# A graph network on one core: six instead of five columns of edge records per group sorted by one-hot matmuls

## The diff under test

One constant goes from 5 to 6. All else follows from it: 126 instead of 105 columns are sorted by matmuls, 266 instead of 287 are scattered, and each of the 20 groups makes 54 instead of 45 weighted rows and as many matmuls, and one more one-hot row each of place and tile.

```diff
-SORT = 5
+SORT = 6
 SORTED = SORT * (G - 8 + 1)
 SCATTERED = T - SORTED
 VALUES = 9
```

## What the kernel has to compute

```python
edge_index = jnp.stack([src, dst])
h = jnp.maximum(_layernorm(x, axis=-1), 0.0)
x = x + _L0_gnn_ref(h, ..., edge_index)               # two graph convolutions: uses the table of counts
h = jnp.maximum(_layernorm(x, axis=-1), 0.0)
x = x + _L1_gnn_ref(h, edge_index, edge_attr_2, ...)  # edge layer: uses the ordered records
h = jnp.maximum(_layernorm(x, axis=-1), 0.0)
x = x + _L2_gnn_ref(h, src, dst, ...)                 # three attention layers
h = jnp.maximum(_layernorm(x, axis=-1), 0.0)
x = x + _L3_gnn_ref(h, edge_index, ...)               # one more attention layer
```

## The kernel as it stood

| | |
|---|---|
| median of 3 runs | 4095.4 us (4094.83 to 4098.56) |
| profiled execution, its own time | 4093.25 us |
| its span | 4091.5 us |
| busy: VectorE, TensorE, ScalarE, GpSimd | 81%, 71%, 66%, 32% |
| counting with sorting | about 300 to 905 us of the span |
| convolutions | about 951 to 1245 us |
| one add to the table on GpSimd in the loop | 1.54 to 1.56 us, 0.30 us before the next |
| one scattered column on GpSimd | 0.96 us, 0.30 us before the next |

### Profiler output for the unedited kernel

The page is one execution under the profiler, slowest core; times in us unless marked ns, Lnnn a source line. Parts: engine busy times, 40 slices in busy tenths (PEclk is TensorE's granted clock), DMA queues, the critical chain, the costliest instruction groups (busy, mean ns, idle before and its releaser), DMA issues. The chain is left out here.

```text
span 4091.5 us, 76426 instructions
## 1 busy us (share of the span) xinstructions
PE 2891.5 (71%) x28223; PEld 2502.4 (61%) x28223; DVE 3307.3 (81%) x5850; ACT 2714.4 (66%) x5607; POOL 1327.9 (32%) x1111
## 2 busy tenths in 40 slices
PE   1215454538971666564699986999969999769997
PEld 0113232325641444344699986999959999669997
DVE  4996767656533888875999977999959999699998
ACT  1226767652123555543899976999949999589997
POOL 1777888877776777740000000000000000000000
PEclk9997676768985666766899997999969999789999
DMA  8222232227732222221021220222111212102122
GB/s 304 30 28 38 28 37 28 19 9 175 180 76 56 54 54 55 53 32 43 13 77 48 63 70 9 60 71 64 37 43 48 62 59 63 47 9 81 48 63 65
DMA packets 327282, 245.41 MB, mean 60 GB/s; under 512 B 83464, under 2 KB 315146, under 8 KB 325898
## 3 DMA queue, kind: packets, MB, share of 16 engines
q1 hardware_dynamic: 243412, 187.18, 15.6%
q0 software_dynamic: 78944, 29.73, 7.6%
q10 hardware_dynamic: 4566, 23.91, 1.5%
HBM read 212.41 MB, written 28.32 MB: 59 GB/s over the span
## 5 line engine op out<-in xcount | busy, mean ns | idle before, releaser
L451 POOL DMA_INDIRECT table<-adj_value,adj_cell x392 | 622.8, 1589 | 218.2 <-issue 145.1
L751 DVE TENSOR_SCALAR_CACHE_REDUCE adj_same<-adj_rows,adj_key 128x1792 bf16<-128x1792 f32 (+1 forms) x392 | 457.7, 1209 | 142.1 <-PE adj_ps_c L524 81.7
L524 PE MATMUL adj_ps_c<-adj_pair,adj_same 128*128 128x2 bf16 x2940 | 130.5, 165 | 488.7 <-DVE adj_same L751 178.4
L1134 POOL DMA_INDIRECT l_row<-node_rows,l_rec x416 | 419.4, 1008 | 134.2 <-issue 126.4
L524 PEld LDWEIGHTS adj_ps_c<-adj_pair,adj_same 128*128 128x128 bf16 x2940 | 125.2, 103 | 542.0 <-issue 516.1
L1668 PE MATMUL g3a_ps<-g_parts,g3a_pos 128*128 128x195 bf16 x2500 | 428.2, 248 | 38.0 <-DVE g3a_side L1774 36.8
L1668 PE MATMUL g0a_ps<-g_parts,g0a_pos 128*128 128x195 bf16 x2500 | 428.9, 248 | 36.5 <-DVE g0a_side L1774 35.1
L1668 PE MATMUL g2a_ps<-g_parts,g2a_pos 128*128 128x195 bf16 x2500 | 427.9, 248 | 37.5 <-DVE g2a_side L1774 35.9
L1668 PE MATMUL g1a_ps<-g_parts,g1a_pos 128*128 128x195 bf16 x2500 | 427.6, 248 | 35.9 <-DVE g1a_side L1774 34.3
L1147 PE MATMUL l_ps<-l_value,l_hot 128*128 128x260 f32 x832 | 329.5, 555 | 163.3 <-DVE l_acc L1315 90.0
L1670 PE MATMUL g0a_ps<-g_parts,g0a_side 128*128 128x195 bf16 x2500 | 428.7, 248 | 0.0
(11 more groups left out here) (425 smaller groups left out, 7188.9 us busy)
## 6 DMA issues: line engine op xcount, KB each, us to landing
gcn_cols<-table SPq DMA_DIRECT2D x24, 1600.0 KB
g_cols<-table SPq DMA_DIRECT2D x32, 1024.0 KB, 5.5
adj_rows<-key_rows SPq DMA_DIRECT2D x28, 896.0 KB
table<-zeros ACTq DMA_DIRECT2D x8, 2512.5 KB, 27.0
g_cols<-table SPq DMA_DIRECT2D x16, 1152.0 KB, 5.8
g_cols<-table SPq DMA_DIRECT2D x24, 768.0 KB, 4.7
g_er<-er_rows SPq DMA_DIRECT2D x64, 256.0 KB, 3.5
g_cols<-table SPq DMA_DIRECT2D x12, 864.0 KB, 5.1
```

The source lines that it names most:

```text
L451: pool.indirect_dma_start(out=table.rearrange("(w o) -> w o", o=1), out_offset=bass.IndirectOffsetOnAxis(cell[:, u, k:k + 1], 0), in_=valu ...
L524: last = pe.matmul(ps[u][:, 2 * k:2 * k + 2], same[:, r * GT + k, :], equal, start=(j == 0 and k == 0), stop=False, skip_group_check=True)
L751: dve.tensor_scalar(same[:, r * GT + j:(r + 1) * GT, :].rearrange("p k q -> p (k q)"), rows[:, u, j * P:GT * P], key[:, bass.ds(n * GT + j ...
L1134: pool.indirect_dma_start(out=row[:, u, k, :], out_offset=None, in_=node_rows, in_offset=bass.IndirectOffsetOnAxis(rec[:, j, 0:1].bitcast( ...
```

## Expected

The prediction took ScalarE's weighing followed by TensorE's turn, some 29 us, to bound the counting loop once lengthened, starving GpSimd. Kernel before, loop loss and scattering saving: 4095 + 90 - 26 = 4159 us, 8 in 10 between 4143 and 4174.

## Timing with the edit

New time over old: 1.0128, so slower.

With six columns per group the kernel takes 4148.75 us (median of 4 runs, 4141.32 to 4149.67) against 4095.11 us before (median of 4 runs, 4093.52 to 4098.56): ratio 1.0128, 95% interval 1.0112 to 1.0144, 53.6 us slower. The forecast was 4159 us, 4143 to 4174. The profiled execution took 4141.32 us, the fastest of the four, with a span of 4139.5 us; before it was 4091.5.

What follows compares the result with a forecast made beforehand.

Steps and rivals of the forecast that it cites:

- about 3 us of earlier work in hand: Counting loop: GpSimd runs only about 3 us behind its ready cells, so 3 us come off the loop's loss.
- a second chain: Counting loop: ScalarE's weighing and TensorE's turn do not overlap, together some 29 us, about as long as GpSimd's 28.6 us.
- 2.65 us of weighing: Counting loop, ScalarE: six columns add nine weighted rows at 0.294 us each, 2.65 us a turn.
- 1.6 us of matmuls: Counting loop, TensorE: nine more matmuls at 0.17 us each, 1.6 us a turn.
- 0.2 us on VectorE: Counting loop, VectorE: added one-hot rows cost about 0.2 us a turn, on the second chain.
- the loop's total: Counting loop and last sorting batch: about 87 to 92 us lost, entered as 90 in the net.
- a last batch: Sorting after the counting loop: lengthens by the same 4.4 us and may add up to that.
- Twenty turns at 4.4: Counting loop: 4.4 us more in each of twenty turns, 89 us before the 3 us in hand.
- The saving: Convolutions: GpSimd sets the stage's end by 31 us, so 21 columns less to scatter take off 26.5 us in full.
- 63.5 of the forecast: End of the convolutions: net delay of 63.5 us, from 90 us lost in the loop and 26.5 us saved in scattering.

## Afterwards

### Why the direction and the mechanism held, and which terms were too large

The main cause of the 53.6 us: a turn of the counting loop got 4.24 us longer (from 29.04 to 33.28 us, mean of 19 turns), because weighing on ScalarE and the turn of TensorE run one behind the other. GpSimd, which had about 3 us of earlier work in hand, then waited for ScalarE's values in each of the 20 sorting groups. That cost 85.2 us at the loop's end; 26.5 us came back at the end of the convolutions.

The prediction said that a second chain as long as GpSimd's own work bounds the loop, although GpSimd stood still for only 0.30 us between its DMAs (0.54 us at most in the trace before, from 400 to 870 us). Right: with exactly the same work, but with the sorting matmuls put behind the counts of each turn, so that TensorE's counts no longer wait for the weighted rows, the kernel took 4060.06 us, 0.9924 of the time before (0.9907 to 0.9940). So the added work is a loss only in the order in which the counts wait for the weighted rows.

The Trainium skill, Perfetto Trace Analysis, section "Identifying the Most-Contended Engine", takes occupancy, the time an engine is busy, as the way to the bottleneck. In this loop that is GpSimd before and after (busy 472 us of 570, then 484 us of 655), which has as many adds and scatters in the loop as before; the loop got longer all the same, so the measurement decides for the chain. The Trainium skill, Perfetto Trace Analysis, section "Optimization Strategy", has one look for the gaps on the engine that is being optimised and for what ends them. In the trace of the change GpSimd's gaps, 82.2 us in 20 waits, end with ScalarE's copy of the values; one step further back, TensorE's gap of up to 18.4 us a turn ends with ScalarE's last weighted row. Before the change GpSimd had no such gap, while TensorE's, 15.45 us in one turn, was already there.

The prediction's terms of a turn were 2.65 us of weighing, 1.6 us of matmuls and 0.2 us on VectorE. With one column's weighing taken away from the change (its records are then left out) the turn fell by 2.58 us and the kernel to 4096.64 us; with one column's matmuls taken away instead the turn fell by 1.68 us and the kernel to 4109.11 us. Both terms were sized right, and the two add up to the 4.24 us to 0.02, which leaves nothing for VectorE's 0.2; that term was not tried by itself. The weighted rows follow one another at 15.87 / 54 = 0.294 us, for 128 elements per partition. The Trainium skill, VectorE: DVE Perf Modes, section "The TRN2 errata — SBUF-src ops pay a fixed extra latency per instruction", gives 224 cycles and one per element at 1.2 GHz for ScalarE from SBUF to SBUF, 293 ns as an estimate; the trace agrees with 294 ns.

What was too large is the loop's total, taken as 90 us out of 87 to 92. It measured 85.2. The prediction's own terms, 89 us less 3 in hand and up to 4.4 more for a last batch, give 86 to 90.4 and not 87 to 92. Twenty turns at 4.4 were 89 us; the cells of the last group came 85.9 us later (5.4 us by the first sorting group's copy of its values, then 19 turns of 4.24). And the prediction let the last batch of sorting, behind the loop, add up to 4.4 us. It added nothing: the copy of the sorted records started at 987.59 and their store to DRAM was issued at 989.51, while GpSimd was still busy with its last scatter until 989.64, and the next stage began at 995.25, 5.6 us behind GpSimd as before (904.41 and 910.02). GpSimd's end, not the batch's, sets the end of the stage. What GpSimd had in hand, from the start of ScalarE's copy to its first add in the last group, was 2.95 us before and 0.95 us in the change, so 2 instead of 3 us came off; the first add behind the wait then took 2.94 us instead of 1.61, which gave 1.3 of it back: 85.9 - 2.0 + 1.3 = 85.2 us.

The saving was forecast as 21 x 1.26 = 26.5 us in full. Right: the trace of the change gives 26.5, and the kernel before with 21 columns fewer scattered (left out) and nothing else changed took 4065.07 against 4092.72 us, 27.7 less. That it came in full rests on GpSimd's margin of 31.7 us in the convolutions; 5.5 us of it are left.

85.2 - 26.5 = 58.7 us at the end of the convolutions, against 63.5 of the forecast; the edge layer began 57.0 us later, since its load followed GpSimd's last scatter by 7.6 instead of 9.3 us. These are figures of the traced execution, the fastest of the four. The medians, 53.6 us apart, belong to executions without a trace, so where the remaining 3 us lie is not shown; the stages behind that load, which the change doesn't touch, differ between executions by more than that (2831 to 2848 us to the end in the six traces), and why they do is not settled.

### What to carry to other kernels

An engine that shows no waits can still have no slack: compare when its input is ready with when it takes it, at the start and the end of the loop, before giving "idle" engines more work. If an engine's turn begins with a wait for another engine's last result, the two times add, and idle time on both is no room. Work that has no reader in the same turn belongs behind the step that others wait for; here that order turned 53.6 us lost into 32.7 us won, most of it the scattering saved (27.7 us by itself).

### What was not expected of the hardware

GpSimd's first indirect add after a wait for its values is often slower than those behind it. From GpSimd's timeline of the change:

```profile
893.40 0.17 ACT L597 CAST adj_value<-adj_ps_c 128x14 f16<-128x14 f32 x1 [10.53 <-DVE adj_cell L658]
```

```profile
894.35 2.94 POOL L451 DMA_INDIRECT table<-adj_value,adj_cell  x1 [5.66 <-ACT adj_value L597]
...
960.01 2.94 POOL L451 DMA_INDIRECT table<-adj_value,adj_cell  x1 [3.63 <-ACT adj_value L597]
963.26 1.57 POOL L451 DMA_INDIRECT table<-adj_value,adj_cell  x1 [0.30 <-issue]
```

Of the 20 such first adds behind a wait in the change, 10 took 2.93 or 2.94 us, nine 1.60 or 1.75 and one 1.54, against 1.53 to 1.57 for nearly all the rest. What decides between them was not tried.

TensorE's clock falls in the wait for weighing, but the longer wait did not visibly cost more: the turn grew by 4.24 us, which weighing and the matmuls make up. The granted clock (column PEclk) of the first stretch of a turn and of a later one, in the change and before:

```profile
611.20:616.50 5.30, 5.30 (x57) 2.95 (x58) 3.06 (x6) 5.18 (x13) 4.38 (x4) 0.50 0.25 0
618.00:626.00 8.00, 8.00 (x97) 5.01 (x94) 2.53 (x8) 0.00 (x0) 3.54 (x3) 1.00 0.45 115
```

```profile
626.70:632.00 5.30, 5.30 (x57) 2.95 (x57) 3.06 (x6) 5.18 (x13) 4.39 (x4) 0.50 0.23 0
633.50:638.50 5.00, 5.00 (x74) 3.27 (x71) 2.53 (x8) 0.00 (x0) 4.39 (x3) 1.00 0.47 52
```

The other columns are the stretch, its length, busy time with instruction counts of TensorE's matmuls, its weight loads, VectorE, ScalarE and GpSimd, and behind the clock the DMA share and GB/s. After about 15 or 18 us with almost no matmul a turn starts at 0.50, the level of 1.2 GHz, and goes on at 1.00, 2.4 GHz. The nine added matmuls come at the end of the turn, on the higher level. In the change four sorting matmuls held the next counts up by 1.34 us at the start of a turn (577.77 to 579.11) and by 0.70 us later in it (585.01 to 585.71), so at the lower level the nine would have taken about twice their 1.6 us, as an estimate from these rows.
